# Cross-attention block on one core: a new order of the first batch, and six more chunk square sums as products on TensorE

## The chip, the core and the metric

The kernel runs on one core of a Trainium2 chip. The core has TensorE (matrix products into the eight PSUM banks), VectorE, ScalarE and GpSimd, and SyncE, whose queue issues nearly all transfers. The metric is the device time of one execution in microseconds. In the rows PE is TensorE's matmuls, PEld its weight loads, DVE VectorE, ACT ScalarE, POOL GpSimd, SPq and ACTq the DMA-issuing queues of SyncE and ScalarE. A lower time is better.

## What is computed

```python
# x: (4, 512, 512), ctx_2048: (4, 512, 512); DIM 512, 16 heads of 128, N_IMG 257
x = x + xattn(layernorm(x), ctx_2048)      # image keys 0:257, text keys 257:512
x = x + ffn(layernorm(x))                  # quantised to 8 bit and ternary weights, 1408 wide
def xattn(x, context):
    q = rms_norm(x @ q_w + q_b, nq_s)                       # norm over all 2048 columns
    out_txt = sdpa(q, rms_norm(txt @ k_w + k_b, nkt_s), txt @ v_w + v_b)
    out_img = sdpa(q, rms_norm(img @ ki_w + ki_b, nki_s), img @ vi_w + vi_b)
    return (out_txt + out_img) @ o_w + o_b
```

The six attention weights are 512 x 2048 (o_w 2048 x 512), in float32.

## The kernel before

**Number format.** A float32 operand is held as a high and a low float16 half, and each product is three float16 matmuls (helper `triple`, lines 1921 to 1923), so one tile of 128 output columns by 512 rows takes 12 matmuls (`project`). The halves are made by ScalarE (`split_high`, line 973) and then VectorE (`split_low`, line 1372). The scale of a split comes from the sum of squares of the weight chunk.

**Chunks.** Each weight is cut into four chunks of 128 x 2048 floats (1 MB), called WQ, WK, WKI, WV, WVI, WO with a number 0 to 3. Only in batch 0 are the 24 chunks loaded raw, measured, split and stored; later batches load the halves. Before, the sum of squares of 12 chunks (all of WQ, WK, WKI) is a Square activation of ScalarE (`square_sum`, line 966), and that of the other 12 (GRAM_GROUPS, six pairs) is a chunk product: TensorE multiplies each 128-column block of the chunk's upper 16 bits by itself into one PSUM tile (`chunk_products`, line 1963, 16 matmuls a chunk), and VectorE sums the tile's diagonal (`gram_diagonals`, line 1348, two instructions a chunk). In both ways GpSimd then adds over the partitions (`statistics`, line 859) and VectorE makes the scale (`weight_scales`, lines 1331 to 1335).

**Buffers.** The raw chunks of WKI, WV, WVI and WO share eight places (UNIT_OF), and the halves seven (SPLITS); a raw load waits for the last split out of its place, a split for the last store out of its target. The raw WV 3 and WVI 3 lie where halves of WVI 3 and WV 2 go, so that the high half of WVI 3 waits for the low half of WV 3, and that of WV 2 for the low half of WVI 3 (`split_wait`).

**Order.** Every engine has one instruction list, written by hand. Batch 0 runs: transposes of x; `head`, 16 q tiles and then 16 k tiles (j = 0 to 15 in both; in each a q or k tile is projected by TensorE, scaled and squared by ScalarE, cast by GpSimd in `qk_high`, finished by VectorE in `qk_low` and `square_add`), with splits, diagonals and scales between them (`chunk_steps`); then `core`, whose 76 slots hold the scores, softmax and value products of 64 tiles, with 32 projection jobs (v and output tiles) spread over them. After q tile 9 TensorE transposes the context (line 1947) into banks 4 to 7; `context_high` and `context_low` read it, and the k scales (`k_scales`) follow. `last_keys` multiplies the 257th image key by a WVI chunk and stores the row; `bias_row` multiplies the v biases by a WO chunk. At the end of the k tiles stand the last scales, the splits of WV 1 and WVI 1, and `last_keys(3)`; all value tiles wait for the last split, since they write over raw chunks. Batches 1 to 3 and the feed-forward part follow.

## Time and profile before

| | |
|---|---|
| three runs, us | 1246.88, 1247.18, 1248.99 |
| median | 1247.18 |
| profiled execution, own time | 1249.19 |
| its span (first to last instruction) | 1247.4 |
| busy share of TensorE, VectorE, ScalarE, GpSimd | 94%, 87%, 70%, 37% |

The profile is one execution. Its timeline gives for each engine the start and duration of each instruction and, in brackets, how long the engine stood idle before it and on whom it waited. Instructions of one engine overlap at their ends, so that the distance between two starts is what one costs. Of TensorE the start distances count, since the ends are modelled. Times are from the start of the span; batch 0's `head` lies in 19 to 168 us and its `core` from there to about 330 us.

### The profile page before, as it was taken

The numbers are of one execution on the slowest core, as the hardware profiler recorded it, in microseconds if no ns is written. First come the engines' busy times: TensorE is split into PE (matmuls) and PEld (weight loads), VectorE is DVE, ScalarE is ACT, GpSimd is POOL, SyncE is SP. The second block draws the span as 40 slices with busy tenths as digits, with TensorE's granted clock in tenths as the row PEclk, the third lists the DMA queues.
The fourth block names the chain that finished last, engine by engine and source line by source line (L and its number), as shares of the span: only waits on it lengthen the run. The fifth ranks groups of instructions, "written<-read, shape, count | busy, mean of one in ns | idle before, by whom it ended". The sixth has DMA issues, their size and how long they took to land.

```text
span 1247.4 us, 21422 instructions
## 1 busy us (share of the span) xinstructions
PE 1178.0 (94%) x6343; PEld 613.2 (49%) x6343; DVE 1080.5 (87%) x3049; ACT 876.6 (70%) x2001; POOL 464.4 (37%) x963
## 2 busy tenths in 40 slices
PE   4995889999999999999999999999999999999997
PEld 2474634434447844444458544444486444444443
DVE  6898979999978699999868799999596999977885
ACT  6987737877367667775487588773865887746774
POOL 1322305555224235554133255550341455542330
PEclk9997999999999999999999999999999999999999
DMA  9958938998897969997959599979865899786553
GB/s 345 396 206 299 367 144 198 192 222 162 177 294 170 292 159 215 187 204 151 292 172 282 170 202 196 214 151 223 271 200 204 218 189 198 158 251 173 106 113 97
DMA packets 404828, 263.82 MB, mean 212 GB/s; under 512 B 348229, under 2 KB 365253, under 8 KB 393450
## 3 DMA queue, kind: packets, MB, share of 16 engines
q1 hardware_dynamic: 404416, 262.36, 81.2%
q8 instruction: 51, 0.84, 0.3%
q14 instruction: 63, 0.52, 0.1%
q10 hardware_dynamic: 298, 0.11, 0.0%
HBM read 138.91 MB, written 36.86 MB: 141 GB/s over the span
## 4 chain that ended last, share of the span: by engine, by line
PE 54%; DVE 17%; issue 13%; ACT 9%; POOL 3%; DMA 3%; SPq 0%; DVEq 0%; ACTq 0%
PE psum L1921 15%; PE psum L1923 15%; PE psum L1922 15%; PE psum L2196 5%; DVE ring L1756 5%; ACT ring L1154 4%; POOL snmax L904 3%; PE psum L2206 3%; DVE ring L1740 3%; DMA pt<-ring 1%; DVE ws L1372 1%; DVE xres L1711 1%; ACT rob L966 1%; DVE smax L1740 1%; DMA vt<-in_L_xattn_vi_w_dram 1%
## 5 line engine op out<-in xcount | busy, mean ns | idle before, releaser
L1154 ACT ACTIVATE ring<-ring,snmax 128x257 f32<-128x257 f32 (+1 forms) x512 | 254.8, 500 | 122.4 <-POOL snmax L904 122.2
L1921 PE MATMUL psum<-xc,ws 128*128 128x255 f16 (+2 forms) x768 | 238.5, 311 | 16.8 <-ACT ring L1041 8.8
L1922 PE MATMUL psum<-xc,ws 128*128 128x255 f16 (+2 forms) x768 | 238.4, 310 | 0.0
L1923 PE MATMUL psum<-xc,ws 128*128 128x255 f16 (+2 forms) x768 | 238.2, 310 | 0.0
L1740 DVE CUSTOM_DVE_ANT_0 ring<-psum,rob,rq 128x257 f32<-128x257 f32 (+1 forms) x512 | 225.0, 477 | 0.0
L1756 DVE SCALAR_TENSOR_TENSOR ring<-ring,srp 128x257 f16<-128x257 f32 (+1 forms) x512 | 223.6, 481 | 0.8 <-ACT ring L1163 0.8
L904 POOL TENSOR_SCALAR snmax<-smax 128x2 f32<-128x2 f32 x256 | 85.2, 333 | 269.9 <-DVE smax L1740 269.6
L914 POOL TENSOR_SCALAR ring<-ring,srec 128x255 f16<-128x255 f32 x256 | 141.7, 553 | 27.4 <-DMA pt<-ring 3.5
L1163 ACT ACTIVATE ring<-ring,srp 128x257 f16<-128x257 f32 x256 | 127.8, 499 | 2.0 <-POOL srp L910 1.4
L865 POOL CAST kt<-ring 128x512 f16<-128x512 f32 x64 | 65.9, 1040 | 121.0 <-ACT ring L1031 121.0
L1921 PE MATMUL psum<-pt,vt 128*128 128x512 f16 x256 | 97.3, 380 | 11.3 <-DMA pt<-ring 10.8
L1921 PEld LDWEIGHTS psum<-xc,ws 128*128 128x128 f16 x768 | 76.1, 99 | 57.4 <-issue 15.1
L1921 PE MATMUL psum<-kt,qt 128*128 128x512 f16 x256 | 97.7, 382 | 3.9 <-DVE smax L1740 2.9
L1921 PE MATMUL psum<-ws,qt 128*128 128x512 f16 x256 | 97.0, 379 | 3.2 <-DVE qt L1771 3.2
L1921 PE MATMUL psum<-ws,xc 128*128 128x512 f16 x256 | 97.0, 379 | 0.8 <-ACT acc_q L1120 0.8
L1922 PE MATMUL psum<-pt,vt 128*128 128x512 f16 x256 | 97.5, 381 | 0.0
L1923 PE MATMUL psum<-pt,vt 128*128 128x512 f16 x256 | 97.5, 381 | 0.0
L1922 PE MATMUL psum<-kt,qt 128*128 128x512 f16 x256 | 97.3, 380 | 0.0
L1923 PE MATMUL psum<-kt,qt 128*128 128x512 f16 x256 | 97.3, 380 | 0.0
L1923 PE MATMUL psum<-ws,qt 128*128 128x512 f16 x256 | 97.0, 379 | 0.0
L1922 PE MATMUL psum<-ws,xc 128*128 128x512 f16 x256 | 97.0, 379 | 0.0
L1923 PE MATMUL psum<-ws,xc 128*128 128x512 f16 x256 | 97.0, 379 | 0.0
(287 smaller groups left out, 2414.8 us busy)
## 6 DMA issues: line engine op xcount, KB each, us to landing
ws<-w_split SPq DMA_DIRECT2D x50, 1024.0 KB, 6.9
ws<-w_split SPq DMA_DIRECT2D x60, 512.0 KB, 5.3
w_split<-ws SPq DMA_DIRECT2D x16, 1024.0 KB, 5.1
vt<-in_L_ffn_w_dram SPq DMA_DIRECT2D x8, 704.0 KB, 8.9
w_split<-pt SPq DMA_DIRECT2D x5, 1024.0 KB, 5.6
ffn_t<-vt SPq DMA_DIRECT2D x3, 1408.0 KB, 12.0
qt<-in_L_xattn_q_w_dram SPq DMA_DIRECT2D x8, 512.0 KB, 10.2
vt<-in_ctx_dram SPq DMA_DIRECT2D x4, 1024.0 KB, 5.3
```

Source lines behind the costliest of these rows:

```text
L865: pool.tensor_copy((qt, kt)[ph][:, 0, j, :], bufa[:, j % 4, :]).then_inc(s_qkh, 1)
L904: pool.tensor_scalar(snmax[:, n % 8, :], smax[:, n % 8, :], -1.0, None, ALU.mult)\
L914: pool.tensor_scalar(probs(n)[:, N_IMG:S], exps(n)[:, N_IMG:S], srec[:, n % 8, 1:2], SP_, ALU.mult, ALU.mult).then_inc(s_pht, 1)
L1154: e = act.activation(exps(n)[:, c0:c1], exps(n)[:, c0:c1], ACT.Exp, bias=snmax[:, n % 8, k:k + 1], accum_out=ssum[:, n % 8, k:k + 1])
L1163: act.activation(probs(n)[:, 0:N_IMG], exps(n)[:, 0:N_IMG], ACT.Copy, scale=srp[:, n % 8, 0:1]).then_inc(s_phi, 1)
L1740: ins = dve.tensor_tensor_reduce(out=exps(n)[:, c0:c1], in0=bank[n % 3][:, c0:c1], in1=rkb[:, c0:c1], scale=rq[:, 2, u % NT:u % NT + 1], s ...
L1756: ins = dve.scalar_tensor_tensor(out=probs(n)[:, S + c0:S + c1], in0=exps(n)[:, c0:c1], scalar=srp[:, n % 8, k:k + 1], in1=probs(n)[:, c0:c1],
L1921: pe.matmul(dst, lh, rh, start=first, stop=False)
L1922: pe.matmul(dst, lh, rl, start=False, stop=False)
L1923: return pe.matmul(dst, ll, rh, start=False, stop=last)
L2196: mm = pe.matmul(dst[:, 0:n], f_xqt[:, t % 4, k * P:(k + 1) * P], w[:, k * F + c0:k * F + c0 + n], start=(k == 0), stop=(k == NK - 1))
L2206: mm = pe.matmul(down_bank(t), f_hqt[t % 2][:, k * P:(k + 1) * P], w2t[:, k * D:(k + 1) * D], start=(k == 0), stop=(k == NF - 1))
```

## The change

The change touches batch 0 alone.

- The sums of squares of WQ 2, WQ 3 and the four WKI chunks leave ScalarE. Three groups are added at the head of GRAM_GROUPS: G_Q23, G_KI01, G_KI23. TensorE makes the product of Q23 ahead of q tile 0, that of KI01 after q tile 6 and of KI23 after q tile 8; VectorE sums the diagonals after the x halves and after `qk_low` 5 and 8. Before the context is transposed, TensorE now waits for the third diagonal (s_gst 3), because the KI products lie in banks 5 and 6.
- `bias_and_key_parts` is cut in two and moved ahead of q tile 0 on VectorE.
- The split of WVI 3 moves from k tile 3 to 5, of WV 2 from 5 to 6, of WV 0 and WVI 0 from 12 to 13. The product of V0 moves from k tile 9 to 10 on TensorE, its diagonal and statistics from 9 and 10 to 11, and O23's statistics keep their place ahead of cast 13.
- The scales of V1, `v_constants`, `v_scales` and `o_scales` move from behind the k tiles to k tile 15, ahead of the split of WO 3.
- `last_keys(3)` moves from between the first v tiles to slot 3 of `core` (bank 4), `bias_row(3)` to slot 0, and VectorE runs the k norm ahead of the first v tile. The loads of the row of the last key move to SyncE's places 1 and 6 of `core`, its splits to slots 7 and 10.
- SyncE issues the raw loads of WVI 0, WO 3, WVI 1 up to one store earlier.

```diff
-        GRAM_GROUPS = [G_V3, G_V2, G_O01, G_V0, G_O23, G_V1]
+        GRAM_GROUPS = [G_Q23, G_KI01, G_KI23, G_V3, G_V2, G_O01, G_V0, G_O23, G_V1]
         def gram_bank(k):
-            return bank[5 + k % 2]
+            return bank[3] if k == 0 else bank[5 + (k - 1) % 2]
...
+                load_raw(WVI, 0)
                 store_split(12)
-                load_raw(WVI, 0)
...
# ScalarE, head(0), q tiles
                     if b == 0 and j == 7:
                         split_high(WQ, 3)
-                        square_sum(WKI, 0)
-                        square_sum(WKI, 1)
                     if b == 0 and j == 11:
                         split_high(WK, 0)
                         split_high(WKI, 0)
-                        square_sum(WKI, 2)
-                        square_sum(WKI, 3)
...
             x_high(0, [2, 3])
-            square_sum(WQ, 2)
-            square_sum(WQ, 3)
             split_high(WQ, 1)
...
# VectorE
                     qk_low(b, 0, j)
+                    if b == 0 and j == 5:
+                        gram_diagonals(G_KI01)
+                    if b == 0 and j == 8:
+                        gram_diagonals(G_KI23)
...
                     if b == 0 and j == 7:
                         split_low(WQ, 3)
                         weight_scales(G_KI01)
-                        bias_and_key_parts()
...
             x_low(0, [2, 3])
+            gram_diagonals(G_Q23)
             q_constants()
+            key_parts()
             weight_scales(G_Q23)
             q_scales()
             split_low(WQ, 1)
+            bias_parts()
...
# TensorE
                 if b == 0:
+                    chunk_products(G_Q23)
                     pe.wait_ge(s_parc, 1)
...
+                    if b == 0 and j == 6:
+                        chunk_products(G_KI01)
+                    if b == 0 and j == 8:
+                        chunk_products(G_KI23)
                     if b == 0 and j == 9:
+                        pe.wait_ge(s_gst, 3)
                         transpose_context()
...
                 if j == 9:
                     last_keys(0)
+                if j == 10:
                     chunk_products(G_V0)
...
-                    if b == 0 and job[2] == 1:
-                        last_keys(3)
-                    if b == 0 and job[2] == 2:
-                        bias_row(3)
...
                         if s == 0:
                             k_norm_spread(b)
+                            if b == 0:
+                                bias_row(3)
+                        if b == 0 and s == KEYS_SLOT:
+                            last_keys(3)
```

VectorE's list between q tile 7 and q tile 8, before (ws<-qt is the low half of WQ 3; bsc, bvs are the first rows of `bias_and_key_parts`, five more follow):

```order
L1372 SCALAR_TENSOR_TENSOR ws<-qt,sw,ws 128x2048
L1331 TENSOR_SCALAR fb<-astat 128x2
L1332 TENSOR_SCALAR uw<-astat 128x2
L1334 TENSOR_SCALAR uw<-uw 128x2
L1335 RECIPROCAL sw<-uw 128x2
L1453 TENSOR_SCALAR bsc<-amx 128x1
L1454 TENSOR_SCALAR bsc<-bsc 128x1
L1456 TENSOR_SCALAR bsc<-bsc 128x1
L1457 RECIPROCAL bsc<-bsc 128x1
L1458 TENSOR_SCALAR bvs<-bvo,bsc 128x16
L1459 SCALAR_TENSOR_TENSOR bvs<-bvo,bsc,bvs 128x16
```

The same place with the change (qt<-ring is `qk_low` 8, acc_q its square, acc_k<-psum,ident the diagonals of KI23):

```order
L1384 SCALAR_TENSOR_TENSOR ws<-qt,sw,ws 128x2048
L1343 TENSOR_SCALAR fb<-astat 128x2
L1344 TENSOR_SCALAR uw<-astat 128x2
L1346 TENSOR_SCALAR uw<-uw 128x2
L1347 RECIPROCAL sw<-uw 128x2
L1522 TENSOR_TENSOR qt<-ring,qt 128x512
L1531 TENSOR_TENSOR acc_q<-acc_q,ring 128x512
L1360 ISA acc_k,stat<-psum,ident 128x128
L1360 ISA stat 128x1
L1360 ISA acc_k,stat<-psum,ident 128x128
```

The twelve small rows are gone from here, and the diagonals that TensorE waits for stand two tile steps behind the split of WQ 3.

VectorE's list from the splits at k tile 3 on, before (in this order the low halves of WK 2, WKI 2, WV 3 and WVI 3):

```order
L1372 SCALAR_TENSOR_TENSOR ws<-kt,sw,ws 128x2048
L1372 SCALAR_TENSOR_TENSOR ws<-xres,sw,ws 128x2048
L1372 SCALAR_TENSOR_TENSOR xc<-pt,sw,xc 128x2048
L1372 SCALAR_TENSOR_TENSOR pt<-pt,sw 128x2048
L1507 TENSOR_TENSOR kt<-ring,kt 128x512
L1516 TENSOR_TENSOR acc_k<-acc_k,ring 128x512
```

With the change:

```order
L1384 SCALAR_TENSOR_TENSOR xc<-pt,sw,xc 128x2048
L1522 TENSOR_TENSOR kt<-ring,kt 128x512
L1531 TENSOR_TENSOR acc_k<-acc_k,ring 128x512
L1343 TENSOR_SCALAR fb<-astat 128x2
L1344 TENSOR_SCALAR uw<-astat 128x2
L1346 TENSOR_SCALAR uw<-uw 128x2
L1347 RECIPROCAL sw<-uw 128x2
L1367 TENSOR_SCALAR csv<-uw,csc 128x1
L1522 TENSOR_TENSOR kt<-ring,kt 128x512
L1531 TENSOR_TENSOR acc_k<-acc_k,ring 128x512
L1384 SCALAR_TENSOR_TENSOR pt<-pt,sw 128x2048
```

The split of WVI 3 (pt<-pt) has gone behind k tiles 4 and 5.

ScalarE's list at the end of the splits, before (acc_q<-psum is `last_keys`, vt<-psum the first v tiles):

```order
L973 ACTIVATE pt<-vt,sw 128x2048
L973 ACTIVATE ws<-vt,sw 128x2048 x2
L1120 ACTIVATE acc_q<-psum,csv 4x512
L1122 DMA v_last<-acc_q 4x512
L1120 ACTIVATE acc_q<-psum,csv 4x512
L1122 DMA v_last<-acc_q 4x512
L1129 ACTIVATE vt<-psum,svs 128x512 x3
```

With the change:

```order
L989 ACTIVATE pt<-vt,sw 128x2048
L989 ACTIVATE ws<-vt,sw 128x2048 x2
L1131 ACTIVATE acc_q<-psum,csv 4x512
L1133 DMA v_last<-acc_q 4x512
L1140 ACTIVATE vt<-psum,svs 128x512 x3
```

The second of the two `last_keys` no longer stands ahead of the first v tiles.

## Rows read from the trace of the kernel before

**Rows 1.** Page: the span, and section 4, the chain's shares by engine.

```profile
span 1247.4 us, 21422 instructions
PE 54%; DVE 17%; issue 13%; ACT 9%; POOL 3%; DMA 3%; SPq 0%; DVEq 0%; ACTq 0%
```

**Rows 2.** Busy time by stretch (us), then granted clock, DMA share, GB/s.

```profile
core 0: us, PE busy (x) PEld busy (x) DVE busy (x) ACT busy (x) POOL busy (x), PEclk, DMA share, GB/s
20.00:30.00 10.00, 9.15 (x43) 3.93 (x42) 7.41 (x25) 9.81 (x9) 0.40 (x1) 1.00 1.05 387
94.00:168.20 74.20, 54.15 (x400) 37.17 (x398) 65.96 (x110) 49.79 (x65) 17.28 (x16) 0.88 0.82 307
178.50:240.00 61.50, 61.19 (x284) 27.77 (x284) 58.72 (x201) 46.54 (x143) 29.05 (x76) 1.00 0.87 193
```

**Rows 3.** Timeline, ScalarE: start, duration, line, operation; in brackets idle before it.

```profile
13.00 2.00 ACT L966 ACTIVATE rob<-qt,tiny 128x2048 bf16<-128x2048 f32 x1 [1.02 <-DMA qt<-in_L_xattn_q_w_dram]
30.24 0.76 ACT L1012 ACTIVATE ring<-psum,bvec,avec 128x512 f32<-128x512 f32 x1
84.17 0.57 ACT L1039 ACTIVATE ring<-psum,par,sqs 128x257 f32<-128x257 f32 x1 [3.58 <-DVE acc_q L1516]
```

**Rows 4.** Timeline of TensorE, the same columns.

```profile
31.81 0.38 PE L1921 MATMUL psum<-xc,ws 128*128 128x512 f16 x1 [1.19 <-ACT acc_q L1021]
48.39 1.91 PE L1947 MATMUL psum<-ident,vt 128*128 128x128 f32 x16
50.13 0.38 PE L1921 MATMUL psum<-xc,ws 128*128 128x512 f16 x1
65.67 2.00 PE L1963 MATMUL psum<-pt 128*128 128x128 bf16 x32
104.99 0.37 PE L1921 MATMUL psum<-xc,ws 128*128 128x257 f16 x1 [8.83 <-ACT ring L1041]
147.57 1.89 PE L1963 MATMUL psum<-vt 128*128 128x128 bf16 x16 [3.70 <-DMA vt<-in_L_xattn_vi_w_dram]
168.27 0.58 PE L1921 MATMUL psum<-ws,clt 128*4 128x512 f16 x1 [3.24 <-DVE ws L1372]
175.97 1.89 PE L2107 MATMUL psum<-pt,bvs 128*2 128x512 f16 x8
178.51 1.16 PE L2046 MATMUL psum<-ring,ones 128*128 128x128 f32 x8
```

**Rows 5.** Timeline of VectorE, the same columns.

```profile
53.67 0.17 DVE L1331 TENSOR_SCALAR fb<-astat 128x2 uint32<-128x2 uint32 x1 [0.77 <-POOL astat L859]
54.73 0.22 DVE L1453 TENSOR_SCALAR bsc<-amx 128x1 f32<-128x1 f32 x1
57.37 0.68 DVE L1507 TENSOR_TENSOR qt<-ring,qt 128x512 f16<-128x512 f32 x1
57.97 0.68 DVE L1516 TENSOR_TENSOR acc_q<-acc_q,ring 128x512 f32<-128x512 f32 x1
62.78 2.72 DVE L1323 SCALAR_TENSOR_TENSOR xc<-psum,sc,xc 128x512 f16<-128x512 f32 x4
76.30 0.23 DVE L1427 TENSOR_SCALAR bvec<-nb,gsc 128x16 f32<-128x16 f32 x1
86.46 0.29 DVE L1348 CUSTOM_DVE_ANT_0 rob<-psum,ident 128x128 bf16<-128x128 f32 x1
103.06 2.35 DVE L1372 SCALAR_TENSOR_TENSOR pt<-pt,sw 128x2048 f16<-128x2048 f32 x1 [2.15 <-ACT pt L973]
156.71 2.35 DVE L1372 SCALAR_TENSOR_TENSOR pt<-vt,sw,pt 128x2048 f16<-128x2048 f32 x1 [0.83 <-ACT pt L973]
175.01 0.15 DVE L1533 TENSOR_SCALAR rk<-psum 128x4 f32<-128x4 f32 x1
```

**Rows 6.** Timeline of GpSimd, the same columns.

```profile
126.91 0.61 POOL L865 CAST kt<-ring 128x512 f16<-128x512 f32 x1 [3.87 <-ACT ring L1031]
135.05 2.10 POOL L865 CAST kt<-ring 128x512 f16<-128x512 f32 x1 [1.19 <-ACT ring L1031]
```

More of the change, by code:

```diff
@@ L510, in ended_in, with gram_scratch, square_sums @@
             return [j for j, half in slot_halves(s) if half == 1]
-        GRAM_GROUPS = [G_V3, G_V2, G_O01, G_V0, G_O23, G_V1]
+        GRAM_GROUPS = [G_Q23, G_KI01, G_KI23, G_V3, G_V2, G_O01, G_V0, G_O23, G_V1]
         def gram_bank(k):
-            return bank[5 + k % 2]
+            return bank[3] if k == 0 else bank[5 + (k - 1) % 2]
+        def gram_scratch(k, n):
+            room, slot = (acc_k[:, :].bitcast(BF16), 2 * k + n) if k < 3 else \
+                (junk.rearrange("p a n -> p (a n)"), 2 * (k - 3) + n)
+            return room[:, slot * P:(slot + 1) * P]
+        def square_sums(groups):
+            return sum(len(es) for g, es in enumerate(groups) if g not in GRAM_GROUPS)
         def gram_tile(k, n):
@@ L524, in build, with row_slot @@
         ROW_SLOT, SPREAD_SLOT = 1, 6
+        KEYS_SLOT = 3
+        def row_slot(b, c):
+            if b == 0 and c < 2:
+                return 7 + 3 * c
+            return [s for s in range(N_SLOTS) if ("v", c, NT - 1) in ended_in(s)][0]
         FFN_AHEAD = 3
@@ L646, in first_head @@
                     store_split(n)
-                load_row(0, 0)
                 for t in (4, 5, 6):
@@ L761, in core @@
                     weights(b, u)
-                    if u == 0:
-                        row(b, 0)
-                    if u == 1:
+                    if b == 0 and u == 1:
+                        load_row(0, 0)
+                    if u == (6 if b == 0 else 1):
                         row(b, 1)
@@ L857, in statistics @@
                 else:
-                    pool.wait_ge(s_ast, sum(len(es) for es in STAT_GROUPS[:g + 1]))
+                    pool.wait_ge(s_ast, square_sums(STAT_GROUPS[:g + 1]))
                 pool.partition_all_reduce(astat[:, c0:c1], stat[:, c0:c1], P, RADD).then_inc(s_arq, 1)
@@ L889, in head @@
                         statistics(G_O01)
-                    if b == 0 and j == 10:
+                    if b == 0 and j == 11:
                         statistics(G_V0)
@@ L1167, in core @@
                             v_high(b, job[1], job[2])
-                            if job[2] == NT - 1:
-                                row_high(b, job[1])
+                    for c in range(NC):
+                        if row_slot(b, c) == s:
+                            row_high(b, c)
+                    if b == 0 and s == KEYS_SLOT + 1:
+                        last_keys(3)
                     if s >= LAG_O and (s - LAG_O) % NT == 0:
@@ L1623, in chunk_steps @@
                     split_low(WV, 3)
-                    split_low(WVI, 3)
                 if j == 4:
@@ L1628, in chunk_steps @@
                 if j == 5:
+                    split_low(WVI, 3)
+                if j == 6:
                     split_low(WV, 2)
-                if j == 6:
                     gram_diagonals(G_O01)
@@ L1766, in core @@
                         job_read(b, job)
+                    for c in range(NC):
+                        if row_slot(b, c) == s - 1:
+                            row_low(b, c)
                     if s >= LAG_OLOW and (s - LAG_OLOW) % NT == 0:
@@ L1958, in chunk_products @@
                     pe.wait_ge(loaded, value)
-                    upper = chunk.rearrange("p a n -> p (a n)").bitcast(BF16)\
-                                 .rearrange("p (n two) -> p n two", two=2)[:, :, 1]
                     for m in range(NK * 4):
-                        part = upper[:, m * P:(m + 1) * P]
+                        upper = chunk[:, m // 8, :].bitcast(BF16).rearrange("p (n two) -> p n two", two=2)[:, :, 1]
+                        part = upper[:, (m % 8) * P:(m % 8 + 1) * P]
                         mm = pe.matmul(gram_tile(k, n), part, part, start=(m == 0), stop=(m == NK * 4 - 1))
```

80 lines of the change are left out of this document (42 added, 38 removed).

## The prediction

> **What bounds the kernel now.** I read the page first for its span, 1247.4 us, and the shares of the chain that ended last: 54% of it runs over TensorE, 17% over VectorE, 9% over ScalarE [rows 1]. Those are averages over stages, so the busy time by stretch comes next. From 178.5 us on TensorE has work in 61.19 of 61.5 us at a granted clock of 1.00 [rows 2]: in `core` TensorE is the bound, and what batch 0's head loses or wins arrives there as one shift and stays one. Between 94 and 168.2 us, the k tiles with their splits, VectorE works 65.96 of 74.2 us and TensorE 54.15 [rows 2]: VectorE bounds there, with 8.24 us of slack. In the first ten microseconds after the x tiles ScalarE works 9.81 of 10 [rows 2]; it is the engine that q tile 0 waits for. The last view is the timeline of each engine: by 84 us ScalarE itself waits 3.58 us for VectorE [rows 3], so ScalarE's share in the bound ends with the q tiles. Just before 168.27 TensorE stands idle for 3.24 us until VectorE's last low half [rows 4]. A change to the head can be followed up to that low half, then over the short stretch to the packed part.
>
> The sum below is made on this profiled execution, whose own time is 1249.19, 1.8 over its span. It gives a shift; I apply it to the median of the runs, 1247.18.
>
> **The removed squares.** Six Square activations of 2.00 us with their reads, some 2.1 each [rows 3], leave ScalarE: about 12.4 us. Two stand ahead of q tile 0. Without them ScalarE would come to q tile 0 4.2 us earlier, but the squares of WK 0 and WK 1, which stay ahead of it, wait for their chunks. The queue moves 387 GB/s [rows 2]; a chunk of 1.05 MB is 2.7 us. WQ 1, whose square waits for it, landed at 13.0 [rows 3]; WK 1 comes five chunks' time behind it (WQ 2, WQ 3, the second half of x and small loads, WK 0, WK 1), at 13.0 + 5 x 2.7 = 26.5, and its square and read end at 28.9. q tile 0's reading moves from 30.24 [rows 3] to 28.9, a gain of 1.3, and q tile 4 on TensorE, which waits for that reading, from 31.81 [rows 4] to 30.7 (1.1 of it). The other four squares free ScalarE at q tiles 7 and 11, where VectorE follows.
>
> **The added products and diagonals.** Thirty-two products take 2.00 us [rows 4]; three groups add 6.0 us to TensorE. Q23 stands ahead of q tile 0 while TensorE would wait for weights anyway, and costs nothing. The diagonals are two pairs of short instructions of 0.29 us [rows 5] with a read each, some 0.42 us a group, 1.3 us on VectorE in all. What VectorE loses at Q23's diagonal ahead of q tile 0 it had as idle time, since it waited for ScalarE's squares.
>
> **The new wait at the context transposes.** A q tile costs TensorE (65.67 - 50.13) / 6 = 2.59 us [rows 4]. With q tile 4 at 30.7, three tiles end at 38.5, KI01 takes 1.9 (its second chunk pair has landed by then), q tiles 7 and 8 end at 45.6, KI23 at 47.4, q tile 9 at 50.0. VectorE's third diagonal stands behind q tile 8, whose second row starts at 57.97 and takes 0.60 to the next one, 58.57 [rows 5]. From that go the 1.4 us of the start (the gain in VectorE's first q steps), the 0.77 us that the scales of KI01 waited for their statistics, and the small rows from 54.73 to 57.37, 2.64 us [rows 5]; two diagonal groups add 0.84. The third diagonal is done at 54.6; by adding up the list row by row I get 54.2. TensorE, done at 50.0, waits 4.2 to 4.6 us. In this trace an idle time of TensorE of 3.24, 3.70 or 8.83 us is followed by rows at half the clock [rows 4] (the matmuls after 168.27 take 0.58 us against 0.38 later). So I add 1.6 us for the transposes (1.91 at full clock [rows 4]). They end at 57.5 to 57.9, where they ended at 50.1; ScalarE took them up only at 57 before, since it stood behind the KI squares, so the reading moves little. But TensorE's q tiles 10 to 15 come behind the transposes too: tile 10 ends at 60.1, tile 11 at 62.7, its reading and its cast take 2.6, and `context_low`, which stands behind `qk_low` 11, starts at about 66.5 against 62.78 [rows 5]: 3.7 us later. One microsecond of that is won back by 76.30, where the k scales end [rows 5], since VectorE had small waits on the way that now vanish. **VectorE enters the k tiles 2.8 us late.**
>
> **The k tiles.** No work is removed here beyond one all-reduce's wait. So it is a question of VectorE's slack: of the 8.24 us idle [rows 2] 6.75 stand in eight bracketed waits, the first 2.15 at WVI 3's low half, the last 0.83 at VI0's [rows 5]; the rest are gaps under 0.25 us. With WVI 3 two tiles and WV 2 one tile on, the 2.15 us wait (VectorE for ScalarE's high half of WVI 3, which itself waits for the low half of WV 3) and most of its followers go; so does TensorE's idle time of 8.83 us [rows 4], which costs nothing by itself. What I expect to be left: 0.8 where WVI 2's low half follows, 0.3 at WO 1's, and 1.2 and 1.3 at tiles 12 and 13, because V0 and O23's diagonals now stand one or two tiles later and GpSimd's cast of the tile stands behind the all-reduce that waits for the diagonal (a cast is 0.61 to 2.10 us [rows 6]; I take the short one, to which a cast with VectorE idle is nearest). With 1.5 us of small gaps that is 5.1 us of idle time instead of 8.2. The 2.8 us of delay are thereby paid with 3.1: **the last low half ends at about 168.0 instead of 168.2, -0.2.** The raw load of WVI 1, for which TensorE waits 3.70 us at 147.57 [rows 4], is issued one store earlier; TensorE is not the bound there, so I cost it at nothing.
>
> **The way into the packed part.** Before, from the last low half to the end of the k-norm spread (178.51 + 1.16 = 179.67 [rows 4]) it is 11.5 us. `last_keys(3)` and the first v tiles stand between. Now VectorE makes the k norm at once: from 175.01 [rows 5] to 178.51 it took 3.5 us, and does so from 168.1 on, to 171.6. TensorE has v tiles to do from 168.1, but idled before them: half clock, so the spread takes 2.1 us instead of 1.16. Then come `bias_row(3)`, 1.89 us at full clock [rows 4], 2.3 with part of it at the lower, and slot 1. That is 3.5 + 2.1 + 2.3 = 7.9 us against 11.5, 3.6 saved. But `last_keys(3)`, twelve matmuls of 512 columns, 2.6 us at full clock by the q tile's price, now stands in slot 3 of a stretch in which TensorE has 0.3 us free in 61.5 [rows 2]: it is paid whole. **-3.6 + 2.6 = -1.0**, less 0.2 for the row of the last key, whose split and load move to slots that have room.
>
> **The sum.** -0.2 - 1.0 + 0.2 = -1.0. Predicted 1247.18 - 1.0 = 1246.2. Bounds for the unknown terms: the new wait between none and 6 us (VectorE passes 3.7 on, or nothing), the slack that is left to absorb it between 2 and 5.1, the tail's gain between 0.5 and 2.5. The likeliest case by itself runs from 1243.8 to 1248.6.
>
> **A rule weighed.** GpSimd's casts of the same shape take 0.61 in one row and 2.10 in another [rows 6], and in this trace the long ones stand beside a busy VectorE. The Trainium skill, page "SBUF — State Buffer", section "Who interferes with whom", says that the two engines share a port pair under an exclusive lock, held for the whole instruction by whoever issued first, and that VectorE instructions with two SBUF inputs contend with GpSimd's reads. By that rule a cast that VectorE waits for meets no VectorE instruction and takes its 0.61: the sum stays. If the all-reduce and cast meet the splits instead, it is the second rival.
>
> **Rival one: the transposes do not wait (faster).** For: VectorE's list is 10 us long between q tiles 4 and 8, and its waits may shrink more than I count, or TensorE may come later (KI01 waits for a chunk, q tiles 4 to 8 for readings), so that diagonal and TensorE meet. Then VectorE is not 2.8 late but 2.2 early at the k scales (1.3 of the start, 0.77 of the wait, and 2.64 of small rows, less 1.3 of diagonals and the rest of waits). The slack does not eat all of a shift to the left: five microseconds less at the k scales, taken at full value since VectorE bounds, end at 1241, at best 1238. Against: a gap of four microseconds must close. Chance 0.30.
>
> **Rival two: GpSimd in the way at k tiles 12 and 13 (slower).** The mechanism: V0's and O23's diagonals come later, all-reduce and cast follow in GpSimd's list, and `qk_low` of tiles 12 and 13 waits for the cast with all of VectorE behind it. With casts of 2.10 instead of 0.61 and long all-reduces, twice (1.5 + 0.7), the wait grows by 4.4 us: 1250.6. It decides as soon as VectorE reaches the diagonal later than ScalarE has the tile ready for the cast. Against: GpSimd had 3.87 us of idle time ahead of its cast at 126.91 [rows 6], so that it is seldom the last. Chance 0.20. Short of it lie one long cast and one short.
>
> **Rival three: nothing arrives.** The squares leave ScalarE, where they were in the way only at the start; TensorE's wait and VectorE's slack swallow the rest. This is near the forecast (0.50 together), with the k tiles' slack the one part that could make it +2 or -2.
>
> **How the numbers follow.** A measurement of this kernel can tell about 0.2%, 2.5 us, from no change. Of the forecast's 0.50, 0.06 lies below 1244.7 and 0.04 above 1249.7; of rival one 0.27 of 0.30 is faster by over 0.2%; of rival two 0.19 of 0.20 slower. Faster 0.33, slower 0.23, same 0.44 (0.40 of the forecast and the rest of the rivals). The range that leaves 2 in 10 out is 1240.5 to 1250.5.
>
> **What would show it.** In the profile of the changed kernel: q tile 0's reading on ScalarE at about 28.9; TensorE idle for some 4 us up to 54.4, waiting for VectorE's diagonal, and the transposes at half clock; `context_low` at 66.5; the k scales' end at 79; no wait of 2.15 us at WVI 3's low half; the last low half at 168.0; the spread over at about 174, slot 1 at 176, and `last_keys(3)` 2.6 us in slot 3. If TensorE doesn't wait before the transposes, rival one stands; if `qk_low` 12 or 13 waits over 2 us for GpSimd, rival two. The forecast is wrong at its root if the shift at the last low half isn't carried on to the end unchanged.

## The result and the profile after

| | before | changed |
|---|---|---|
| median of six runs each, us | 1247.79 | 1252.13 |
| lowest and highest | 1245.91, 1248.99 | 1251.00, 1253.92 |
| ratio of changed to before, 95% interval | | 1.0038 (1.0028 to 1.0047) |
| profiled execution, own time and span | 1249.19, 1247.4 | 1252.01, 1250.2 |

The kernel became slower by 0.38%, where the prediction said 1246.2 (-1.0 us) within 1240.5 to 1250.5. The six runs of before are the three known ones and three more. The profiled execution of before lies 1.4 us over its median and that of the changed kernel at its own, so that the two traces lie only 2.8 us apart, and the medians 4.3. Up to the k scales two other traces of the same code (e3 and e11 below) came to the same places within 0.5 us. In the k tiles they differ by 2 us, and the trace of before is one of the longer ones there; that is told below, under the order of the k tiles.

The timeline of TensorE of the changed kernel, first the wait ahead of the context transposes, then the way into the packed part (columns as in [rows 4]):

```profile
46.12 1.08 PE L1987 MATMUL psum<-ring 128*128 128x128 bf16 x16
49.41 0.38 PE L1948 MATMUL psum<-xc,ws 128*128 128x512 f16 x1
55.28 3.67 PE L1972 MATMUL psum<-ident,vt 128*128 128x128 f32 x16 [5.49 <-DVE stat L1360]
58.74 0.63 PE L1946 MATMUL psum<-xc,ws 128*128 128x512 f16 x1
61.30 0.38 PE L1946 MATMUL psum<-xc,ws 128*128 128x512 f16 x1
...
175.73 1.16 PE L2079 MATMUL psum<-ring,ones 128*128 128x128 f32 x8 [3.58 <-DVE ring L1557]
176.82 1.89 PE L2140 MATMUL psum<-pt,bvs 128*2 128x512 f16 x8
185.87 0.38 PE L1946 MATMUL psum<-ws,clt 128*4 128x512 f16 x1
```

q tile 9 ends at 49.6. TensorE then stands for 5.49 us until VectorE has summed the third diagonal (`stat`), where the transposes started without a wait at 48.39 before [rows 4]. Behind the wait the clock is at its lower level: the sixteen transposes take 3.67 us instead of 1.91, and the first six matmuls of q tile 10 stand 0.43 us apart instead of 0.22, up to 61.30.

VectorE's timeline in the same kernel (columns as in [rows 5]):

```profile
43.68 0.90 DVE L1522 TENSOR_TENSOR qt<-ring,qt 128x512 f16<-128x512 f32 x1
50.17 2.34 DVE L1384 SCALAR_TENSOR_TENSOR ws<-qt,sw,ws 128x2048 f16<-128x2048 f32 x1
54.93 0.29 DVE L1360 CUSTOM_DVE_ANT_0 acc_k<-psum,ident 128x128 bf16<-128x128 f32 x1
64.29 0.69 DVE L1522 TENSOR_TENSOR qt<-ring,qt 128x512 f16<-128x512 f32 x1 [7.86 <-POOL qt L881]
67.94 0.69 DVE L1522 TENSOR_TENSOR qt<-ring,qt 128x512 f16<-128x512 f32 x1 [2.36 <-POOL qt L881]
69.16 2.72 DVE L1335 SCALAR_TENSOR_TENSOR xc<-psum,sc,xc 128x512 f16<-128x512 f32 x4
82.45 0.23 DVE L1439 TENSOR_SCALAR bvec<-nb,gsc 128x16 f32<-128x16 f32 x1
142.72 0.69 DVE L1522 TENSOR_TENSOR kt<-ring,kt 128x512 f16<-128x512 f32 x1 [1.09 <-POOL kt L881]
146.52 0.69 DVE L1522 TENSOR_TENSOR kt<-ring,kt 128x512 f16<-128x512 f32 x1 [1.29 <-POOL kt L881]
167.72 4.59 DVE L1384 SCALAR_TENSOR_TENSOR ws<-vt,sw,ws 128x2048 f16<-128x2048 f32 x2
172.24 0.14 DVE L1548 TENSOR_SCALAR rk<-psum 128x4 f32<-128x4 f32 x1
190.71 0.49 DVE L1759 CUSTOM_DVE_ANT_0 ring<-psum,rob,rq 128x257 f32<-128x257 f32 x1 [2.25 <-PE psum L1948]
210.60 0.74 DVE L1692 SCALAR_TENSOR_TENSOR vt<-acc_q,gsc,vt 1x512 f16<-1x512 f32 x1 [1.72 <-ACT vt L1147]
```

VectorE itself now waits 7.86 and 2.36 us for q tiles 10 and 11, which come behind the transposes (qt<-ring; xc<-psum is `context_low`, bvec the last instruction of the k scales). `context_low` starts at 69.16 instead of 62.78, the k scales end at 82.45 instead of 76.30 [rows 5]: 6.2 us late. Two thirds of it are left where the last two low halves start, 167.72 against 163.56, 4.2 us late. Then VectorE makes the k norm at once (172.24), and the first score maximum of `core` is even 2.8 us earlier than before. That lead is gone within a few slots: VectorE waits 2.25 us for the scores behind `last_keys(3)` and 1.72 us for a row of the last key. The same stretches of time as in [rows 2] (columns as there; the changed kernel is 6.2 to 4.2 us behind in the second one, so the work in it is not quite the same):

```profile
20.00:30.00 10.00, 9.44 (x45) 4.08 (x44) 9.16 (x36) 7.54 (x9) 1.06 (x2) 1.00 1.05 385
94.00:168.20 74.20, 60.31 (x475) 42.27 (x473) 66.87 (x123) 55.78 (x70) 21.25 (x20) 0.93 0.79 298
178.50:240.00 61.50, 61.27 (x278) 26.50 (x278) 53.37 (x185) 45.17 (x137) 27.62 (x70) 1.00 0.85 189
```

ScalarE is relieved early on (7.54 us of work in ten against 9.81), and between 94 and 168.2 us VectorE works 66.87 us against 65.96: its slack shrank by 0.9 us only. From 178.5 to 240 us TensorE is as full as before, but VectorE has only 53.37 us of work in the 61.5, against 58.72 [rows 2]. It works less there and has to do it later, when it has no time left: between 260 and 300 us VectorE has work in 39.66 of 40 us in both kernels, and TensorE is the one with idle time. Before first, changed below:

```profile
260.00:300.00 40.00, 38.11 (x176) 16.63 (x175) 39.66 (x144) 30.95 (x103) 22.60 (x59) 1.00 1.11 211
```

```profile
260.00:300.00 40.00, 38.33 (x173) 16.26 (x172) 39.66 (x144) 30.49 (x101) 22.04 (x57) 1.00 1.06 216
```

### The profile page after: what moved, and what is told of

Its sections match the earlier page's. It is cut to its first block, busy times and chain, and to the rows that moved or that the text cites. A ratio compares the mean times of both kernels' runs of the same rounds, so it can differ in the third digit from the quotient of the medians.

```text
span 1250.2 us, 21601 instructions
## 1 busy us (share of the span) xinstructions
PE 1185.3 (95%) x6428; PEld 618.7 (49%) x6439; DVE 1081.7 (87%) x3061; ACT 865.1 (69%) x1989; POOL 473.0 (38%) x963
## 4 chain that ended last, share of the span: by engine, by line
PE 51%; DVE 14%; issue 11%; ACT 5%; POOL 3%; DMA 2%; SPq 0%; DVEq 0%; ACTq 0%
PE psum L1946 14%; PE psum L1948 14%; PE psum L1947 14%; DVE ring L1775 5%; PE psum L2229 5%; ACT ring L1165 4%; POOL snmax L920 3%; PE psum L2239 3%; DVE ring L1759 3%; DMA pt<-ring 2%; DVE xres L1729 1%; DVE smax L1759 1%; DVE qt L1793 1%; DVE kt L1302 0%; DVE vt L1692 0%
## 5 line engine op out<-in xcount | busy, mean ns | idle before, releaser
L881 POOL CAST kt<-ring 128x512 f16<-128x512 f32 x64 | 69.1, 1088 | 120.6 <-ACT ring L1047 120.5
L1946 PE MATMUL psum<-ws,qt 128*128 128x512 f16 x256 | 97.0, 379 | 3.8 <-DVE qt L1793 3.8
L1946 PE MATMUL psum<-ws,xc 128*128 128x512 f16 x256 | 97.0, 379 | 0.0
L1947 PE MATMUL psum<-ws,qt 128*128 128x512 f16 x256 | 97.0, 379 | 0.0
L1948 PE MATMUL psum<-ws,qt 128*128 128x512 f16 x256 | 97.0, 379 | 0.0
L1948 PE MATMUL psum<-ws,xc 128*128 128x512 f16 x256 | 97.0, 379 | 0.0
```

The lines of the kernel that those rows point to most:

```text
L881: pool.tensor_copy((qt, kt)[ph][:, 0, j, :], bufa[:, j % 4, :]).then_inc(s_qkh, 1)
L1946: pe.matmul(dst, lh, rh, start=first, stop=False)
L1947: pe.matmul(dst, lh, rl, start=False, stop=False)
L1948: return pe.matmul(dst, ll, rh, start=False, stop=last)
```

## The experiments

To compare traces I use five marks, each the start of one instruction: the end of the k scales and the last two low halves on VectorE (76.30 and 163.56 before), and on GpSimd the negated maxima of the scores of slots 0, 8 and 16 (182.28, 199.14, 220.16 before), given as the difference to before. For the changed kernel the last three are -2.8, +2.6 and +3.5.

| kernel | k scales end | last low halves | slot 0 | slot 8 | slot 16 | median | ratio to before, 95% interval |
|---|---|---|---|---|---|---|---|
| before | 76.30 | 163.56 | 0 | 0 | 0 | 1247.79 | 1 |
| changed | 82.45 | 167.72 | -2.8 | +2.6 | +3.5 | 1252.13 | 1.0038 (1.0028 to 1.0047) |
| e1 early diagonals | 74.42 | 159.05 | -10.5 | -3.2 | -2.6 | 1245.50 | 0.9988 (0.9979 to 0.9997) |
| e2 changed, old tail | 81.83 | 166.00 | +3.5 | +3.5 | +3.5 | 1251.74 | 1.0041 (1.0028 to 1.0053) |
| e3 before, new tail | 75.93 | 163.65 | -6.3 | +0.2 | +0.3 | 1247.51 | 1.0001 (0.9993 to 1.0010) |
| e4 changed, old k tiles | 81.00 | 166.60 | -3.2 | +3.1 | +3.8 | 1253.06 | 1.0049 (1.0036 to 1.0061) |
| e5 before, wait added | 79.39 | 165.01 | +1.6 | +1.6 | +1.6 | 1250.48 | 1.0033 (1.0020 to 1.0045) |
| e6 WKI squares on ScalarE | 73.61 | 158.73 | -11.3 | -4.8 | -3.3 | 1244.80 | 0.9978 (0.9969 to 0.9987) |
| e7 e1, row late | 74.49 | 159.10 | -10.5 | -3.3 | -1.9 | 1245.74 | 0.9988 (0.9980 to 0.9997) |
| e8 e1, bias row first | 74.38 | 158.57 | -11.9 | -8.5 | -7.9 | 1241.11 | 0.9951 (0.9939 to 0.9963) |
| e10 e6, bias row first | 73.56 | 158.27 | -12.2 | -8.8 | -7.6 | 1240.30 | 0.9941 (0.9929 to 0.9954) |
| e11 e3, bias row first | 75.82 | 161.33 | -9.1 | -5.7 | -5.1 | 1243.96 | 0.9968 (0.9956 to 0.9981) |
| e12 changed, bias row first | 80.97 | 166.37 | -4.1 | -0.7 | +0.1 | 1249.20 | 1.0010 (1.0001 to 1.0019) |

Each ratio is to runs of before on the same chip (medians 1246.91 to 1248.44 beside the experiments), so the ratios compare better than the medians do.

### The wait ahead of the transposes

**e1** sums the diagonals of KI23 ahead of the low half of WQ 3, not behind q tile 8:

```diff
                     if b == 0 and j == 7:
+                        gram_diagonals(G_KI23)
                         split_low(WQ, 3)
...
-                    if b == 0 and j == 8:
-                        gram_diagonals(G_KI23)
```

> The changed kernel, with VectorE's diagonals of KI23 moved from behind q tile 8 to ahead of the low half of WQ 3 (before q tile 8). Theory W (the wait of TensorE ahead of the context transposes, 5.49 us in the changed kernel, is what makes it slower): the third diagonal is done at about 50.6 us, TensorE's wait falls from 5.49 to 1 to 1.5 us, the transposes run at the full clock and end near 52.5 instead of 58.7, the end of the k scales comes some 5 us earlier than 82.45, and the kernel takes 1248 to 1249 us (the changed kernel 1252.1). Rival T (the loss comes from the end of the k tiles and from the keys put into slot 3): the wait goes, but the time stays within 1 us of 1252.

The third diagonal is done at 50.1, and TensorE loses almost nothing. TensorE's and VectorE's timelines of this kernel:

```profile
50.18 1.97 PE L1971 MATMUL psum<-ident,vt 128*128 128x128 f32 x16
51.98 0.38 PE L1945 MATMUL psum<-xc,ws 128*128 128x512 f16 x1
...
49.83 0.28 DVE L1360 CUSTOM_DVE_ANT_0 acc_k<-psum,ident 128x128 bf16<-128x128 f32 x1
61.12 2.72 DVE L1335 SCALAR_TENSOR_TENSOR xc<-psum,sc,xc 128x512 f16<-128x512 f32 x4
74.42 0.23 DVE L1439 TENSOR_SCALAR bvec<-nb,gsc 128x16 f32<-128x16 f32 x1
```

The transposes end at 51.98 instead of 58.74, the k scales come 8.0 us earlier than in the changed kernel, and the ratio goes from 1.0038 to 0.9988: 6.2 us, more than the 3 to 4 expected. Theory W, that the wait ahead of the transposes is what makes the kernel slower, holds, and the size was short. The kernel is now faster than before by about what can be measured.

**e6** goes the other way to the same end: the WKI squares go back to ScalarE (`square_sum` calls back at q tiles 7 and 11, G_KI01 and G_KI23 out of GRAM_GROUPS), and the wait goes with them:

```diff
-        GRAM_GROUPS = [G_Q23, G_KI01, G_KI23, G_V3, G_V2, G_O01, G_V0, G_O23, G_V1]
+        GRAM_GROUPS = [G_Q23, G_V3, G_V2, G_O01, G_V0, G_O23, G_V1]
...
                     if b == 0 and j == 7:
                         split_high(WQ, 3)
+                        square_sum(WKI, 0)
+                        square_sum(WKI, 1)
...
                     if b == 0 and j == 9:
-                        pe.wait_ge(s_gst, 3)
                         transpose_context()
```

> The changed kernel with the sums of squares of the four WKI chunks back on ScalarE in their old places, so that no product lies in banks 5 and 6 before the transposes and TensorE doesn't wait there; Q23 stays a product, and the new order of the k tiles and of the tail stays. Theory W: the k scales' end is at or a little before the 76.3 of before, and the time is 1245.5 to 1247. Rival T: 1250.5 to 1252, since only the wait is gone and it was covered.

Measured 1244.80, ratio 0.9978. The transposes start at 46.61 without a wait and take 1.91. The products of the WKI chunks thus bring nothing over the four squares on ScalarE. Of the moved squares only Q23's are left in e6, and its k scales are 2.7 us earlier than before. No run parts what comes of Q23 from what comes of the twelve small rows of `bias_and_key_parts`, 2.64 us in VectorE's old list, which are out of the way in e6 too. The other part of its lead, 2.1 us up to the last low halves, arises in the k tiles, and most of it is the long form in which the trace of before ran them (below).

**e5** puts one wait of the same kind into the kernel before, and nothing else:

```diff
                     if b == 0 and j == 9:
+                        pe.wait_ge(s_wlo, made(WQ, 3))
                         transpose_context()
```

> The kernel before with one wait added: TensorE transposes the context only after the low half of WQ 3, which ends at 52.9 us, where it was ready at 48.4, a wait of some 4.5 us. Nothing else differs. Theory W: half clock behind the wait, the k scales' end 5 to 6 us later than before, the slack of VectorE in the k tiles takes 2 to 3 of it, and the kernel takes 1250 to 1251 us (before 1247.8). Rival T: q tiles and k tiles have the slack for it and the time is 1247.8 within 0.8.

TensorE's and VectorE's timelines of this kernel:

```profile
52.57 3.67 PE L1947 MATMUL psum<-ident,vt 128*128 128x128 f32 x16 [4.41 <-DVE ws L1372]
56.03 0.63 PE L1921 MATMUL psum<-xc,ws 128*128 128x512 f16 x1
...
65.69 2.72 DVE L1323 SCALAR_TENSOR_TENSOR xc<-psum,sc,xc 128x512 f16<-128x512 f32 x4
79.39 0.23 DVE L1427 TENSOR_SCALAR bvec<-nb,gsc 128x16 f32<-128x16 f32 x1
```

A wait of 4.41 us, again with transposes of 3.67 us behind it, makes the k scales 3.1 us late and costs 0.33% (0.20 to 0.45), some 4 us by the ratio and 3.3 by the medians. The wait alone, in the kernel before, costs nearly what the whole change does. The marks of e5 show only 1.6 us, because they are taken against the one trace of before, which took long in the k tiles; against e11, whose head is the same code in a shorter form, the last low halves of e5 are 3.7 us late (165.01 against 161.33). That the delay at the k scales was 3.1 us and not the 5 to 6 expected has its reason on ScalarE: in the kernel before, it stands behind the squares of WKI and reads q tile 10 only at 55.69, 3 us after TensorE has finished it. In e5 that reading comes at 59.34. So the first 3 us of TensorE's delay meet nobody.

### The way into the packed part

**e2** is the changed kernel with the old tail (the edits of `last_keys(3)`, `bias_row(3)`, the k norm and the rows taken back), **e3** the kernel before with the new tail alone. The core of both, as the edit of e3:

```diff
-                    if b == 0 and job[2] == 1:
-                        last_keys(3)
-                    if b == 0 and job[2] == 2:
-                        bias_row(3)
...
                             k_norm_spread(b)
+                            if b == 0:
+                                bias_row(3)
+                        if b == 0 and s == KEYS_SLOT:
+                            last_keys(3)
```

> The changed kernel with the way into the packed part as before: last_keys(3) and bias_row(3) back among the first v tiles, k norm behind the first v tile, the row of the last key in its old slots. Theory W: the new tail is a gain of about 1 us (the last low half is 4.15 us late in the changed kernel, the maxima of slot 30 are 3.05 late), so undoing it gives 1253 to 1253.5 us. Rival T (the new tail starves VectorE in the first slots, with waits of 2.25 and 1.72 us there, and is the loss): undoing it gives 1249 to 1250.5.

> The kernel before with the new way into the packed part alone: last_keys(3) in slot 3, bias_row(3) in slot 0, the k norm ahead of the first v tile, the rows of the last key in slots 7 and 10. The first maximum of the scores comes 5 to 6 us earlier than the 182.28 of before. Theory N (in slots 0 to 12 TensorE is the bound and has last_keys(3) and all v tiles to do all the same; then VectorE waits 2.25 us for the scores behind last_keys(3) and 1.4 to 2.3 us for the second row of the last key): the lead is gone by slot 16, and the time is that of before, 1247.1, within 1 us. Rival: a lead of 3 us or more stays, 1243.5 to 1245.

e2 gives 1251.74, a ratio of 1.0041: no difference to the changed kernel, neither the 1 us of theory W nor the 2 us the other way. e3 gives 1.0001: nothing. The marks show why. In e3 slot 0 is 6.3 us early and slot 8 0.2 late; in e2 all slots stand at +3.5. The new tail starts the packed part early, and between slots 0 and 8 the whole lead is spent. TensorE's idle time for the norm, TensorE and VectorE in e3:

```profile
171.70 1.65 PE L2058 MATMUL psum<-ring,ones 128*128 128x128 f32 x8 [3.09 <-DVE ring L1550]
173.28 3.02 PE L2119 MATMUL psum<-pt,bvs 128*2 128x512 f16 x8
...
188.30 0.49 DVE L1749 CUSTOM_DVE_ANT_0 ring<-psum,rob,rq 128x257 f32<-128x257 f32 x1 [2.25 <-PE psum L1935]
207.42 0.74 DVE L1682 SCALAR_TENSOR_TENSOR vt<-acc_q,gsc,vt 1x512 f16<-1x512 f32 x1 [0.96 <-ACT vt L1141]
```

TensorE stands 3.09 us for the norm, then runs the spread and the bias rows in 1.65 and 3.02 us instead of 1.16 and 1.89, and then has every matmul of before still to do. From there to slot 8 it has no idle time that the profile shows: its list is the bound, the tail only reorders it, and the lower clock takes 1.6 us. In the changed kernel, where the clock stayed up, the tail did gain: from the last low halves to slot 16 it took 56.0 us, e2 57.6, before 56.6 and e3 56.9. The times don't show that gain against e2, since the head of the changed kernel, the same code, came 1.7 us later in its trace (167.72 against 166.00) and the medians are 0.4 us apart.

**e8** takes that idle time: `bias_row(3)`, which needs nothing of the norm, goes ahead of the spread. The base is e1.

```diff
                         if s == 0:
-                            k_norm_spread(b)
                             if b == 0:
                                 bias_row(3)
+                            k_norm_spread(b)
```

> The kernel with the early diagonals of KI23 (1245.5 us), and bias_row(3) ahead of the spread of the k norm instead of behind it, inside TensorE's wait of 3.58 us for the norm. If TensorE bounds slots 0 to 12, the 1.8 us come off its list, and with a shorter idle time the clock stays up (2.08 us for the spread and 3.58 for the bias rows at half clock there, 1.16 and 1.89 at full): 2 to 4 us less at slot 8, 1 to 3 less at the end, 1243 to 1244.5. If VectorE bounds throughout: no change, 1245.5.

TensorE's timeline, e1 first, e8 below:

```profile
167.07 2.08 PE L2078 MATMUL psum<-ring,ones 128*128 128x128 f32 x8 [3.58 <-DVE ring L1557]
169.07 3.58 PE L2139 MATMUL psum<-pt,bvs 128*2 128x512 f16 x8
```

```profile
162.94 1.89 PE L2139 MATMUL psum<-pt,bvs 128*2 128x512 f16 x8
166.59 1.16 PE L2078 MATMUL psum<-ring,ones 128*128 128x128 f32 x8 [1.76 <-DVE ring L1557]
```

The bias rows run inside the wait, the rest of the wait is 1.76 us, and the clock stays up: 1.16 and 1.89 us against 2.08 and 3.58. At slot 8 that is 5.3 us, where 2 to 4 were expected, and at the end 4.4 (1241.11, ratio 0.9951), where 1 to 3 were: the direction was right and the size too small. Three more kernels put the same edit on other bases:

> The kernel with the WKI squares back on ScalarE (1244.8 us), and bias_row(3) ahead of the spread. Theory F (what the early bias row wins adds to what is won at the transposes, whether by early diagonals or by squares on ScalarE; it is 1.8 us off TensorE's list and the half clock behind its idle time): 1240 to 1241.5 us. Rival (the gain of 4.4 us of the early bias row hangs on the products of the WKI chunks): 1243 or more.

> The kernel before with the new tail (1247.5 us) and bias_row(3) ahead of the spread; all squares as before. Theory F: its spread and bias rows took 1.65 and 3.02 us behind an idle time of 3.09; in full clock and with the bias rows inside the wait that is 1.8 + 1.6 less, so 1243.5 to 1244.5. Rival: 1246.5 or more, the lead lost to VectorE again as in the new tail alone.

> The changed kernel (1252.1 us) and bias_row(3) ahead of the spread, the wait ahead of the transposes kept. Here the spread and the bias rows already ran at the full clock (1.16 and 1.89 us behind 3.58 us of idle time), so theory F (the list of TensorE and the clock are what is won) gives only the 1.8 us of the list: 1250 to 1250.7. Rival (the place of bias_row(3) itself is worth the whole 4.4 us): 1247.5 to 1248.5.

e10, on e6: 0.9941, 1240.30, as theory F has it; the gains add. e11, on e3: 0.9968, 1243.96, inside F's range, so the tail with this edit is worth 0.3% without any of the moved squares. Of the 5.4 us that its trace is ahead of e3's at slot 16, 2.3 are there already at the last low halves, where both have the same code; the edit's own part is 3.1, near the 3.4 of F. e12, on the changed kernel: 1249.20, where F said 1250 to 1250.7 and the rival 1247.5 to 1248.5. It lies between. In its trace slot 16 is 3.4 us earlier than in the changed kernel, of which 1.35 is there already at the last low halves (166.37 against 167.72), where both kernels have the same code; 2.1 come from the edit, near the 1.8 of F. Here no half clock was to be won. Whether the rest is more than the scatter of the head is left open.

The stretch from the start of the last low halves to slot 8 is free of that scatter, and it shows both parts of theory F. It takes 32.1 us in each of e8, e10, e11 and e12. In the changed kernel, with the spread and the bias rows at full clock, it takes 34.0: 1.9 us for the shorter list. In e3, e4 and e6 it takes 35.6 to 35.7, in e1 and e7 36.9 and 36.7, and there the spread and the bias rows together take 4.5 us (e3, e4, e6) and 5.5 us (e1, e7) from start to start, where they take 2.9 in the changed kernel: that is the clock.

**e7** is e1 with the second row of the last key in slot 12 and the third one's load four places later:

```diff
-                return 7 + 3 * c
+                return 7 + 5 * c
...
-                    if u == 7:
+                    if u == (11 if b == 0 else 7):
                         row(b, 2)
```

> The kernel with the early diagonals of KI23 (1245.5 us), and the second row of the last key split in slot 12 instead of 10, the third loaded four places later, so that ScalarE and behind it VectorE don't wait for the row's load (1.37 us there). Theory V (from slot 12 on VectorE is the bound, so each wait of it in the packed slots reaches the end): 1.0 to 1.6 us less, 1244 to 1244.5. Rival (TensorE bounds, VectorE's waits are covered): 1245.5 within 0.5.

1245.74: the time of e1, which is what the rival said, and not the 1244 to 1244.5 of theory V (that from slot 12 on VectorE is the bound). It doesn't refute V either, since the wait only moved. VectorE's timeline of e7 and, of e1, the wait that it replaces:

```profile
216.61 0.74 DVE L1691 SCALAR_TENSOR_TENSOR vt<-acc_q,gsc,vt 1x512 f16<-1x512 f32 x1 [1.53 <-ACT vt L1147]
```

```profile
204.52 0.74 DVE L1691 SCALAR_TENSOR_TENSOR vt<-acc_q,gsc,vt 1x512 f16<-1x512 f32 x1 [1.37 <-ACT vt L1147]
```

The marks speak for theory V: at slot 12 e7 is 1.37 us earlier than e1 (4.0 against 2.6 ahead of before), just the wait that went, and at slot 16, behind the new one, 0.6 later, and it stays so up to slot 63. So do the 39.66 of 40 us that VectorE works later on. But the marks themselves stand behind VectorE, and no run took a wait away without setting up another, so that V is argued and not shown by a time.

### The order of the k tiles

**e4** is the changed kernel with the old order of splits, diagonals and raw loads in the k tiles; the last scales stay at k tile 15. On VectorE:

```diff
                     split_low(WV, 3)
+                    split_low(WVI, 3)
...
                 if j == 5:
-                    split_low(WVI, 3)
-                if j == 6:
                     split_low(WV, 2)
...
                 if j == 9:
+                    gram_diagonals(G_V0)
...
                 if j == 11:
-                    gram_diagonals(G_V0)
-                if j == 12:
                     weight_scales(G_V0)
                     key_row_scale(0)
+                if j == 12:
                     gram_diagonals(G_O23)
-                if j == 13:
                     split_low(WV, 0)
```

> The changed kernel with the old order of the k tiles' splits, diagonals, scales and loads (the moved square sums, the wait ahead of the transposes and the new tail stay). Theory K (the new order lets VectorE regain about 2 us more of the delay than the old one, in which the added wait alone still reached the end with 3.3 us): the waits of 2.15 at WVI 3 and of 0.5 return, and the kernel takes 1253 to 1254.5 us. Rival (the new order's waits for GpSimd's casts at tiles 12 and 13, 1.09 and 1.29 us, make it a loss): 1250 to 1251.

1253.06, ratio 1.0049: some 1 us above the changed kernel, in the direction of theory K, but the intervals overlap. The marks measure it more finely. From the end of the k scales to the last low halves the old order took 87.3, 87.7, 85.6, 85.5 and 85.6 us (before, e3, e5, e11, e4), the new one 84.2 to 85.4 in eight traces. By these numbers the new order is a gain of 0.1 to 3.5 us, and 2.0 in the pair of before and changed. Most of that is not the order, though. Before, e3 and e11 have the same code up to the last low halves, and yet they took 87.3, 87.7 and 85.5 us. They part at k tile 15. ScalarE's and VectorE's rows there in the trace of before, then TensorE's, ScalarE's and VectorE's in e11:

```profile
152.86 0.57 ACT L1029 ACTIVATE ring<-psum,bvec,avec 128x257 f32<-128x257 f32 x1 [2.42 <-PE psum L1923]
154.59 0.69 DVE L1507 TENSOR_TENSOR kt<-ring,kt 128x512 f16<-128x512 f32 x1 [1.34 <-POOL kt L865]
```

```profile
146.44 1.09 PE L1975 MATMUL psum<-vt 128*128 128x128 bf16 x16 [2.48 <-DMA vt<-in_L_xattn_vi_w_dram]
150.20 0.57 ACT L1035 ACTIVATE ring<-psum,bvec,avec 128x257 f32<-128x257 f32 x1 [0.25 <-PE psum L1935]
153.28 0.69 DVE L1515 TENSOR_TENSOR kt<-ring,kt 128x512 f16<-128x512 f32 x1 [0.51 <-POOL kt L871]
```

In before, TensorE waits 3.70 us for the raw WVI 1 and then needs 1.89 us for its product [rows 4], at the lower clock. ScalarE waits 2.42 us for k tile 15, VectorE 1.34 us behind it and then 0.83 [rows 5]. In e11 the load is waited for 2.48 us, the product takes 1.09, and VectorE waits 0.51. e3 goes as before does (3.87, then 1.80 and 0.83), e5 and e4 as e11. So the old order has a long form and a short one of 85.5 to 85.6 us. Against the short form the new order brings 0.1 to 1.4 us, and in the changed kernel 0.2. The executions traced in the long form lie over the medians of their kernels (1249.19 against 1247.79, 1248.27 against 1247.51), those in the short form at or under theirs (e11, e5, e4: 1243.96 against 1243.96, 1250.15 against 1250.48, 1251.84 against 1253.06). That fits, but five executions don't say how often each form comes. What the new order is worth in the median is therefore open, and so is whether it comes from the moved splits or from the earlier load of WVI 1, which no run parts.

## Why the prediction was wrong

The step that failed is **the new wait at the context transposes**, in the size of its term. The prediction named the wait, its cause and its place, and gave it 2.8 us at the k scales; it was 6.15. These 3.35 us are the largest part of the 5.3 between the forecast (-1.0) and the result (+4.3). In its parts:

- Start: ScalarE's reading of q tile 0 was forecast for 28.9 and came at 28.51; right.
- The wait: forecast 4.2 to 4.6 us up to 54.2 or 54.6, measured 5.49 up to 55.28. TensorE was there at 49.6 as forecast (50.0), and VectorE's list was 0.7 to 1.1 us slower than added up.
- The half clock: 1.6 us were put down, for the transposes alone. They lost 1.8, and the first half of q tile 10 lost another 1.3. In all q tile 10 ended at 62.6, not 60.1, and `context_low` started at 69.16, not 66.5: exactly these 2.5 to 2.7 us.
- The microsecond that VectorE was to win back by the end of the k scales: 6.38 late at `context_low`, 6.15 at the end, 0.2 instead of 0.9. A wait of 0.30 us went, but one low half took 2.70 us there instead of 2.35.
- **The k tiles**: forecast was a recovery of 3.1 us, measured 2.0 (6.15 to 4.16) in this pair of traces, and 0.2 against the short form of e11. The waits at tiles 12 and 13 were 1.09 and 1.29, forecast 1.2 and 1.3. Not counted was that three low halves took 2.69 to 2.72 us instead of 2.34 or 2.35 (one went the other way, from 2.71 to 2.34); why is not known. And the load of WVI 1 for which TensorE waits 3.70 us was put at nothing, since TensorE is not the bound there; in that same trace the wait and the lower clock behind it reached VectorE at k tile 15 and made the stretch some 2 us longer.
- **The way into the packed part**: forecast -1.0, measured nothing by the times (e3: 1.0001; e2 against the changed kernel: 0.4 us), and by the traces -0.6 in the changed kernel and +0.2 in e3 at slot 16. The 3.6 us saved up to slot 1 were really 4.9 in the changed kernel, where the clock stayed up, and `last_keys(3)` was 2.6 as forecast. But the prediction took TensorE alone for the bound of the whole packed part. VectorE works 58.72 of 61.5 us there [rows 2] and 39.66 of 40 later, and of what the tail had won at slot 8 (1.6 us) 0.9 were lost up to slot 16, where VectorE waits 1.72 us for a row of the last key.

On the rivals: the first, that the transposes don't wait, was right about how much hangs on them. e1 and e6, which make that case, gave 1245.5 and 1244.8, though, not 1241. A shift to the left in the head was taken at full value; of the 4.5 us that e1 is ahead of before at the last low halves 2.6 are left at slot 16. The lower clock on the spread and the bias rows alone took 2.6 us in e1 (5.5 from start to start instead of 2.9). e8, where `bias_row(3)` stands ahead of the spread, TensorE's list behind the wait is shorter and the clock stays up, gave 1241.11. The second, GpSimd in the way, did not happen: the exposed casts took 0.67 and 0.61 us. GpSimd's timeline of the changed kernel:

```profile
141.73 0.41 POOL L875 PARTITION_ALL_REDUCE astat<-stat  x1 [5.12 <-DVE stat L1360]
142.01 0.67 POOL L881 CAST kt<-ring 128x512 f16<-128x512 f32 x1
145.33 0.41 POOL L875 PARTITION_ALL_REDUCE astat<-stat  x1 [2.64 <-DVE stat L1360]
145.88 0.61 POOL L881 CAST kt<-ring 128x512 f16<-128x512 f32 x1
```

These rows show casts at their short length while VectorE waits (1.09 and 1.29 us). They agree with the rule of the Trainium skill weighed in the prediction ("SBUF — State Buffer", "Who interferes with whom"): no VectorE instruction, no lock, no long cast.

The slower side of the range had been given a mechanism (casts) that was priced, while the mechanism that was forecast itself had an upper bound of 6 us, of which only 3.7 were let through. Had the 6 us been let through whole to the k scales, with the least slack and the least gain that the prediction itself named (3.2, 1.1 and 0.5 us more than the sum), the bound would have been 1251.0. The measured 1252.13 lies beyond that too.

## What to carry to other kernels

A wait on the engine that feeds all others is not priced by its length alone: add the clock behind it, on every instruction up to where the rows show full speed again, and follow it through each list that stands behind. Before work is moved to an engine to free another, put its readers where the wait for them is covered; here a pair of diagonals of 0.4 us, put ahead of one split, was worth 6.2 us. And a lead is worth what the next bound leaves of it: where two engines are each over 90% busy, read the bound of each ten slots, and look for the idle time whose filling also keeps the clock up. Last, one trace of before is one execution: here the same code differed by 2.2 us between two traces ahead of the place where the change was to be measured, so take a second trace before a difference of 2 us is put down to an edit.

## What the runs showed of the hardware

The same idle time of TensorE had two prices. In the changed kernel a wait of 3.58 us for the norm was followed by the spread at full clock (1.16 us), in e1 a wait of exactly 3.58 us at the same place by one of 2.08 us. The work ahead of the wait is nearly the same list in both; the granted clock of the ten microseconds around it was 1.00 in the one and 0.82 in the other. The stretches in question, changed kernel first, then e1 (columns as in [rows 2]):

```profile
168.00:178.00 10.00, 6.42 (x37) 3.60 (x38) 9.52 (x24) 1.84 (x3) 0.00 (x0) 1.00 0.73 301
```

```profile
160.00:170.00 10.00, 6.42 (x29) 3.56 (x29) 8.70 (x23) 1.84 (x3) 0.00 (x0) 0.82 0.67 275
```

Both are the same 6.42 us of TensorE's work in ten. The other traces, by the length of the idle time: those of 4.41 (e5), 5.39 (e2) and 5.49 us (changed, e4, e12) ahead of the transposes were each followed by the lower clock, and those of 1.27 to 1.76 us ahead of the spread (e8, e10, e11, e12) never. In between the length doesn't decide: at the spread 3.58 us cost nothing in the changed kernel, 0.9 us on the spread in e1 and e7 and 0.5 in e6, while the shorter waits of 3.09 us in e3 and 2.77 in e4 cost 0.5 and 0.7. At the product of WVI 1, 1.94 us left the clock up in e12 (1.09 us) and 1.96 us did not in e2 (1.68). So idle times of 2 to 4 us carry a price here that a single trace doesn't show. What decides there stays open.
